# A two-layer AdaLN model: part of the second half's attention preparation moved into the first half's feed-forward

### Which function is being tuned?

```python
h = _layernorm(x, axis=-1) * (1 + ca) + sa          # the modulated state
x = x + ga * _L1_attn_ref(h, ...)

def _L1_attn_ref(x, ...):                           # x is the modulated state
    skip = x
    h = _layernorm(x, ln1_g, ln1_b)                 # a second layernorm, of the modulated state
    src2 = _diff_attn(h, Wq, Wk, Wv, lq1, lq2, lk1, lk2, Wo, bo)   # attention over the heads of one token
    conn = skip + src2
    h2 = _layernorm(conn, ln2_g, ln2_b)
    src3 = jax.nn.relu(h2 @ W1.T + b1) @ W2.T + b2  # 256 -> 1024 -> 256
    return conn + src3
```

### What does the change do?

There are two state buffers, `HB[0]` and `HB[1]`, one for each half, and the one that is not in use by a half's attention serves it as `area0`. VectorE works out, in 18 of the 32 steps of the first half's `mlp` (`LIGHT`), the pieces of three batches (`EARLY`) of the second half: the statistics of x, the modulated state in two steps, and its statistics. GpSimd takes their roots there (`early_root`). The second half's attention then has only the second normalization of those three batches to do, and the whole chain of batch 3. In both halves `r_in` has two buffers in place of four, and ScalarE waits for the low part of step n - 2 before it writes that of step n. Elsewhere `c.H1` becomes `H1`.

```diff
@@ -944,6 +944,7 @@
 
 
 FF = 1024
+EARLY = 3
 
...
     c.ff_ve = c.sb("ff_ve", [P, TJ], ctx=c.layer1)
     c.ff_rs = c.sb("ff_rs", [P, 2, TJ], ctx=c.layer1)
+
+    c.nx_stats = c.sb("nx_stats", [P, TJ, 6], ctx=c.layer1)
+    c.nx_mv = c.sb("nx_mv", [P, 2, EARLY, TJ, 2], ctx=c.layer1)
+    c.nx_ve = c.sb("nx_ve", [P, TJ], ctx=c.layer1)
+    c.nx_rs = c.sb("nx_rs", [P, 2, EARLY, TJ], ctx=c.layer1)
     c.ff_xhat = c.v_room[:, 0].rearrange("p (s t n) -> p s t n", s=2, t=TJ)
     c.ff_h_in = c.v_room[:, 1].rearrange("p (s k n) -> p s k n", s=2, k=KD)
 
...
@@ -974,11 +980,11 @@
     nc = c.nc
     c.phase = f"at{h}_"
     AREA, BY_ACT = TH * DM, 4
-    area0 = c.sb("area0", [P, AREA], ctx=own)
+    H1, area0 = c.HB[h], c.HB[1 - h][:].rearrange("p t n -> p (t n)")
     area1 = c.sb("area1", [P, 2 * AREA], ctx=own)
     area2 = c.sb("area2", [P, 2 * AREA], ctx=own)
-    tok = area0[:].rearrange("p (k t r g) -> p k t r g", k=KD, t=TJ, r=B)
-    OT = area0[:].rearrange("p (a r g j) -> p a r g j", a=H_, r=4, g=GB)
+    tok = area0.rearrange("p (k t r g) -> p k t r g", k=KD, t=TJ, r=B)
+    OT = area0.rearrange("p (a r g j) -> p a r g j", a=H_, r=4, g=GB)
...
@@ -1056,6 +1062,10 @@
         return h * GB + i + 1
 
     LN = [(0, 0), (1, 0), (0, 1), (1, 1), (0, 2), (1, 2), (0, 3), (1, 3)]
+
+    def counted(n):
+
+        return n + 1 if h == 0 else 8 + n - 2 * EARLY + 1
 
     with nc.Block() as block:
...
@@ -1416,41 +1426,63 @@
         def _(dve):
             order = Steps(dve, dve_order, h * 8)
 
-            def layernorm(n):
-                kind, b = LN[n]
-                if kind == 1:
-                    dve.wait_ge(h1_ready, h * B + b + 1)
-                src = [c.X[:, h * TH + (b * TJ + t), :] if kind == 0 else c.H1[:, b * TJ + t, :] for t in range(TJ)]
+            def first_norm(b):
+                n = LN.index((0, b))
+                src = [c.X[:, h * TH + (b * TJ + t), :] for t in range(TJ)]
+                dst = [H1[:, b * TJ + t, :] for t in range(TJ)]
                 for t in range(TJ):
-                    last = dve.bn_stats(stats[:, kind, t, :], src[t])
+                    last = dve.bn_stats(stats[:, 0, t, :], src[t])
                 dve.wait_ge(dve_order, order.did(last))
                 for t in range(TJ):
-                    last = dve.bn_aggr(mv[:, kind, t, :], stats[:, kind, t, :])
+                    last = dve.bn_aggr(mv[:, 0, t, :], stats[:, 0, t, :])
                 last.then_inc(stats_ready, 1)
-                if kind == 0:
-                    dst = [c.H1[:, b * TJ + t, :] for t in range(TJ)]
-                    dve.wait_ge(stats_ready, h * 8 + n + 1)
-                    for t in range(TJ):
-                        last = dve.scalar_tensor_tensor(dst[t], src[t], mv[:, kind, t, 0:1], c.rows1[:, b, 1, :],
-                                                        ALU.subtract, ALU.mult)
-                    last.then_inc(xn_ready, 1)
-                    dve.wait_ge(rstd_ready, h * 8 + n + 1)
-                    dve.wait_ge(xn_ready, h * B + b + 1)
-                    for t in range(TJ):
-                        last = dve.scalar_tensor_tensor(dst[t], dst[t], rs[:, kind, t:t + 1], c.rows1[:, b, 0, :],
-                                                        ALU.mult, ALU.add)
-                    last.then_inc(h1_ready, 1)
-                    return
-                dve.wait_ge(rstd_ready, h * 8 + n + 1)
+                dve.wait_ge(stats_ready, counted(n))
+                for t in range(TJ):
+                    last = dve.scalar_tensor_tensor(dst[t], src[t], mv[:, 0, t, 0:1], c.rows1[:, b, 1, :],
+                                                    ALU.subtract, ALU.mult)
+                last.then_inc(xn_ready, 1)
+                dve.wait_ge(rstd_ready, counted(n))
+                dve.wait_ge(xn_ready, (counted(n) + 1) // 2)
+                for t in range(TJ):
+                    last = dve.scalar_tensor_tensor(dst[t], dst[t], rs[:, 0, t:t + 1], c.rows1[:, b, 0, :],
+                                                    ALU.mult, ALU.add)
+                last.then_inc(h1_ready, 1)
+
+            def second_look(b):
+                n = LN.index((1, b))
+                dve.wait_ge(h1_ready, counted(n) // 2)
+                for t in range(TJ):
+                    last = dve.bn_stats(stats[:, 1, t, :], H1[:, b * TJ + t, :])
+                dve.wait_ge(dve_order, order.did(last))
+                for t in range(TJ):
+                    last = dve.bn_aggr(mv[:, 1, t, :], stats[:, 1, t, :])
+                last.then_inc(stats_ready, 1)
+
+            def second_norm(b):
+                early = h == 1 and b < EARLY
+                means, roots = (c.nx_mv[:, 1, b], c.nx_rs[:, 1, b]) if early else (mv[:, 1], rs[:, 1])
+                if not early:
+                    dve.wait_ge(rstd_ready, counted(LN.index((1, b))))
                 if b:
                     dve.wait_ge(tp_ready, h * 2 * B + 2 * b)
                 for t in range(TJ):
-                    last = dve.tensor_scalar(xhat[:, t, :], src[t], mv[:, kind, t, 0:1], rs[:, kind, t:t + 1],
+                    last = dve.tensor_scalar(xhat[:, t, :], H1[:, b * TJ + t, :], means[:, t, 0:1], roots[:, t:t + 1],
                                              ALU.subtract, ALU.mult)
                 last.then_inc(xhat_ready, 1)
 
-            for n in range(8):
-                layernorm(n)
+            if h == 0:
+                for b in range(B):
+                    first_norm(b)
+                    second_look(b)
+                    second_norm(b)
+            else:
+                second_norm(0)
+                first_norm(EARLY)
+                second_norm(1)
+                second_look(EARLY)
+                second_norm(2)
+                second_norm(EARLY)
+
             def scaled(out, in_):
                 return dve.tensor_scalar(out, in_, float(D_ ** -0.5), None, ALU.mult)
 
...
@@ -1543,12 +1575,13 @@
 
     w1 = c.sb("w1", [P, 2, KD, FF], F32R, ctx=own)
     w2 = c.sb("w2", [P, 2, MF, DM], F32R, ctx=own)
+    H1 = c.HB[h]
     w1_in, w2_in, b2 = c.w1_in, c.w2_in, c.b2
     b2_row = c.sb("b2_row", [P, 2, DM], F32R, ctx=own)
     pick_in, pick = c.sb("pick_in", [P, P], ctx=own), c.sb("pick", [P, P], F32R, ctx=own)
     stats, mv, ve, rs, xhat, h_in = c.ff_stats, c.ff_mv, c.ff_ve, c.ff_rs, c.ff_xhat, c.ff_h_in
     hT = c.sb("hT", [P, 2, 2, KD, TJ * P], F32R, ctx=own)
-    r_in = c.sb("r_in", [P, RING, TJ * P], ctx=own)
+    r_in = c.sb("r_in", [P, 2, TJ * P], ctx=own)
     rT = c.sb("rT", [P, RING, 2, TJ * P], F32R, ctx=own)
     tp = c.ps("tp", [P, KD, 512], ctx=own)
     f1 = c.ps("f1", [P, 2, 512], ctx=own)
...
+    LIGHT = [(0, 0), (0, 1), (0, 2), (0, 3), (0, 7), (1, 0), (1, 1), (1, 7), (2, 0), (2, 1), (2, 4), (2, 6), (2, 7),
+             (3, 0), (3, 1), (3, 4), (3, 5), (3, 6)]
 
     def nth(n):
 
...
+
+            def early_root(b, kind):
+                n = 2 * b + kind
+                pool.wait_ge(nx_seen, n + 1)
+                if n:
+                    pool.wait_ge(nx_root, n)
+                pool.tensor_scalar(c.nx_ve[:], c.nx_mv[:, kind, b, :, 1], EPS, None, ALU.add).then_inc(nx_pool, 1)
+                pool.wait_ge(nx_pool, n + 1)
+                pool.tensor_tensor(c.nx_rs[:, kind, b], c.nx_ve[:], c.mhalf[:, 0:TJ], ALU.pow).then_inc(nx_root, 1)
+
+            if h == 0:
+                early_root(0, 0)
+            root(2)
+            if h == 0:
+                early_root(0, 1)
+            root(3)
+            if h == 0:
+                for b in range(1, EARLY):
+                    for kind in range(2):
+                        early_root(b, kind)
 
...
+                if n >= 2:
+                    act.wait_ge(r_low, nth(n - 2))
                 col = COL["b1"] + m
                 act.activation(rT[:, n % RING, 0, :], f1[:, n % 2, :], ACT.Relu, bias=c.cols[:, col:col + 1])
-                act.activation(r_in[:, n % RING, :], f1[:, n % 2, :], ACT.Relu,
+                act.activation(r_in[:, n % 2, :], f1[:, n % 2, :], ACT.Relu,
                                bias=c.cols[:, col:col + 1]).then_inc(rT_ready, 1)
...
@@ -1707,11 +1767,44 @@
             def r_split(b, m):
                 n = b * MF + m
                 dve.wait_ge(rT_ready, nth(n))
-                low_part(dve, rT[:, n % RING, 1, :], r_in[:, n % RING, :], rT[:, n % RING, 0, :]).then_inc(r_low, 1)
+                low_part(dve, rT[:, n % RING, 1, :], r_in[:, n % 2, :], rT[:, n % RING, 0, :]).then_inc(r_low, 1)
+
+            def early(p):
+
+                b, piece = divmod(p, 6)
+                kind = piece // 4
+                xs = [c.X[:, TH + b * TJ + t, :] for t in range(TJ)]
+                hs = [c.HB[1][:, b * TJ + t, :] for t in range(TJ)]
+                if piece in (0, 4):
+                    if kind:
+                        dve.wait_ge(nx_done, b + 1)
+                    if 2 * b + kind:
+                        dve.wait_ge(nx_seen, 2 * b + kind)
+                    for t in range(TJ):
```

(52 more changed lines are left out.)

### What did one profiled run look like?

How to read it: one execution, slowest core, us unless ns; L and a number is a source line. 1 busy time by engine, 2 the same in 40 slices (tenths; PEclk the granted TensorE clock), 3 DMA queues, 4 the chain that set the end, 5 groups by cost and what they waited for, 6 DMA issues and landing times. The chain is left out here.

```text
span 1294.5 us, 24361 instructions
## 1 busy us (share of the span) xinstructions
PE 1056.7 (82%) x9655; PEld 915.2 (71%) x9656; DVE 810.9 (63%) x1476; ACT 669.9 (52%) x1095; POOL 380.2 (29%) x319
## 2 busy tenths in 40 slices
PE   5979996997993896766899589677689959489996
PEld 4658886996992475655799447465579959389996
DVE  5695664548648549975654664997665566635554
ACT  5573632433422556884555255688455535455553
POOL 1000001004004418990100141799010021045553
PEclk9899997998996997997899799799899975689998
DMA  8040002000000000011000000001100049344441
GB/s 281 1 137 1 1 1 102 1 1 1 1 1 1 1 9 28 27 46 34 1 1 1 1 0 9 27 27 44 37 1 1 1 177 375 132 144 141 136 134 50
DMA packets 45658, 68.42 MB, mean 53 GB/s; under 512 B 5793, under 2 KB 37298, under 8 KB 45428
## 3 DMA queue, kind: packets, MB, share of 16 engines
q1 hardware_dynamic: 39224, 45.39, 10.3%
q0 software_dynamic: 4992, 19.54, 4.7%
q10 hardware_dynamic: 1344, 2.11, 0.4%
HBM read 46.02 MB, written 17.73 MB: 49 GB/s over the span
## 5 line engine op out<-in xcount | busy, mean ns | idle before, releaser
L1190 ACT COPY at_area<-at_work 128x512 f32<-128x512 f32 (+1 forms) x136 | 91.3, 710 | 91.7 <-PE at_work L1298 38.2
L52 DVE TENSOR_TENSOR ml_rT<-ml_r_in,ml_rT 128x512 fp32r<-128x512 f32 x64 | 44.2, 690 | 91.7 <-ACT ml_r_in L1611 91.5
L1610 ACT ACTIVATE ml_rT<-ml_f,cols 128x512 fp32r<-128x512 f32 x64 | 44.3, 693 | 86.0 <-PE ml_f L47 86.0
L2198 PE MATMUL moe_up<-moe_hsT,moe_w_up 128*128 128x128 f32 x624 | 77.6, 279 | 0.0
L2198 PEld LDWEIGHTS moe_up<-moe_hsT,moe_w_up 128*128 128x128 f32 x624 | 74.5, 195 | 0.1
L2212 PE MATMUL moe_dn<-moe_w,moe_aT 128*128 x312 | 73.8, 380 | 0.0
L1338 PE MATMUL at_work<-l_k_room,at_area 32*32 32x128 f32 x2048 | 48.1, 294 | 30.4 <-DVE l_t_room L1475 28.1
L45 PE MATMUL ml_f<-ml_w,ml_rT 128*128 128x256 f32 x256 | 72.5, 283 | 0.0
L47 PE MATMUL ml_f<-ml_w,ml_rT 128*128 128x256 f32 x256 | 72.4, 283 | 0.0
L46 PE MATMUL ml_f<-ml_w,ml_rT 128*128 128x256 f32 x256 | 72.4, 283 | 0.0
L1298 PE MATMUL at_work<-w_qk,at_area 128*128 128x512 f32 x128 | 62.9, 648 | 10.9 <-ACT at_area L1186 10.9
(11 more groups left out here) (326 smaller groups left out, 3331.1 us busy)
## 6 DMA issues: line engine op xcount, KB each, us to landing
moe_w<-in_moe_w SPq DMA_DIRECT2D x16, 512.0 KB, 9.8
row_dram<-X SPq DMA_DIRECT2D x16, 512.0 KB, 5.2
l_k_room<-at_area SPq DMA_DIRECT2D x128, 32.0 KB, 1.8
row_dram<-moe_hrow SPq DMA_DIRECT2D x8, 512.0 KB, 7.7
X<-in_x SPq DMA_DIRECT2D x6, 512.0 KB, 10.0
rows<-mod_rows_dram SPq DMA_DIRECT2D x1, 3072.0 KB, 11.1
w_ffn<-in_w_ffn SPq DMA_DIRECT2D x1, 2048.0 KB, 15.7
l_k_room<-in_w SPq DMA_DIRECT2D x2, 1024.0 KB, 4.9
```

The costliest lines, as they stand in the source:

```text
L1190: return act.copy(out, in_)
L1610: act.activation(rT[:, n % RING, 0, :], f1[:, n % 2, :], ACT.Relu, bias=c.cols[:, col:col + 1])
L2198: last = pe.matmul(up[:, j % 2, m, :], w_up[:, j % 2, k, m * P:(m + 1) * P], hsT[:, j % 2, k, :], start=(k == 0), stop=(k == KD - 1))
```

### What were the times without the change?

| what | value |
|---|---|
| median of three runs | 1291.0 us (1287.4 to 1291.22) |
| the profiled execution, its own time | 1296.28 us |
| its span | 1294.5 us |
| PE busy | 1056.7 us (82%) |
| DVE busy | 810.9 us (63%) |
| ACT busy | 669.9 us (52%) |
| POOL busy | 380.2 us (29%) |

### What was expected?

TensorE was taken to bound the feed-forward and, after waiting for VectorE's first normalized tile, the second attention. Sum: 1291.0 - 8.7 (earlier start) + 0.5 (first slots) - 1.0 (clock), about 1281.8 us, between 1277.5 and 1285.0.

### Faster or slower?

The kernel now needs 0.83% less time.

The changed kernel takes 1280.67 us in the median (1279.01 to 1283.75), the kernel before 1289.79 us in the median of the runs beside it. The ratio is 0.9917, with a 95% interval of 0.9897 to 0.9937: faster by 0.8%, or 1289.79 x 0.0083 = 10.7 us, between 8.1 and 13.3. The profiled execution took 1280.53 us, with a span of 1278.8 us.

A forecast was written before the change was run, and what follows sets the result against it.

The forecast's parts named there:

- main step: Head of the second attention: with batch 0's whole chain replaced by the 1.38 us normalization, TensorE starts 8.7 us earlier.
- 0.5 us too much: First feed-forward: 0.5 us was added to the time for pieces in the slots near the stage's start.
- 1.0 us of gain that did not come: TensorE's first batch in the second attention: a faster clock after a shorter pause, counted as 1 us of a possible 3.2.
- TensorE sets the pace behind it: Second attention, from the first normalized tile on: TensorE is the slower engine, with later transposes 9.53 us apart.
- the chain of the fourth batch: Second attention: batch 3's own chain, about 7.2 us of VectorE work, hides under TensorE's first batch.
- The moved work costs nothing in the feed-forward: First feed-forward: 21.6 us of VectorE work fits as 18 pieces, at most 1.67 us each, under 2.13 us of idle time.
- The shorter ring: Feed-forward: two buffers in place of four suffice for the relu's output, since VectorE waits for ScalarE there.

### Why was the prediction right?

The prediction was 1281.8 us, between 1277.5 and 1285.0; it came out at 1280.67 us, 10.7 us under the kernel before by the ratio (8.1 to 13.3), where 9.2 had been forecast. Its main step held, and two small terms of its sum did not. They were 0.5 us too much and 1.0 us of gain that did not come, of opposite sign, so they partly cancel, and that is luck. The time is nearer to the forecast (1.1 us) than the gain is (1.5 us), because the forecast counted from 1291.0 us, the median of three runs, where six give 1289.79.

- **The cause: one chain ahead of TensorE's first tile.** A batch's chain is its two statistics and the modulated state between them. It was said that of all that VectorE does at the head of the second attention only batch 0's chain lies on the path, worth 8.7 us. It did: TensorE's pause between the stages fell from 14.63 to 5.97 us, by 8.66 us, and the stretch from VectorE's first instruction to the transposes of the heads from 52.63 to 43.73 us. With batch 0 alone prepared early the kernel took 1282.63 us, 0.9931 of the time before (8.9 us less), and the stretch 43.22 us; with batches 1 and 2 prepared early and not batch 0 it took 1291.86 us, ratio 1.0005. So the first chain out of three gives the gain, and two thirds of the moved work give none.
- **TensorE sets the pace behind it.** This held, but not batch by batch. The transposes of the last three batches are 9.54 and 9.53 us apart before and 9.53 and 9.51 us after, while VectorE takes 9.95 us for a batch that it prepares whole. It doesn't fall behind over four batches, because TensorE's first batch is longer: 12.66 us before, at a mean granted clock of 0.66, and 11.90 us with only batch 0 early, where the last tile was ready 1.2 us before it was asked for. An estimate from these rows: with a first batch of 9.53 us there, TensorE would have waited about 0.4 us for each of the three later tiles, 1.2 us in all. In the changed kernel the chain of the fourth batch, which stayed in the second attention, ran from 724.24 to 732.59 us, under TensorE's first batch (724.38 to 736.83), as forecast.
- **The moved work costs nothing in the feed-forward.** It was argued from 2.13 us of idle time in a step against pieces of at most 1.67 us. With all 18 pieces run early, and all of it done again in the second attention, the time was 1.0006 of the one before (0.9986 to 1.0025). The 0.5 us allowed for the first steps was a term too much: from VectorE's first relu split (the low part of a 128x512 tile) to its fourth it was 7.14 us with pieces (batch 0 alone early) and 7.14 us without (before). The rest of that stage took 96.86 to 96.88 us in six kernels with 0, 6, 12 or 18 pieces. The changed kernel's own first steps took 8.19 us, and so did those of the kernel with batches 1 and 2 early, which has no piece there: that microsecond goes with TensorE's granted clock, 0.73 and 0.72 in a window of 4 us there, against 1.00 in the kernel before.
- **The shorter ring costs nothing that can be measured.** Two buffers for the relu's output and nothing else of the change but the state buffers gave 1.0017 (0.9991 to 1.0042).
- **The clock gives next to nothing back: this step failed.** The prediction counted 1 us because TensorE's pause shrinks from about 15 to 6 us; the first batch became 0.2 us shorter. In the changed kernel the clock falls within the pause and stands at 0.50 when TensorE starts again:

```profile
718.00:720.00 2.00, 0.40 (x4) 1.00 0.00 0
720.00:722.00 2.00, 0.00 (x0) 1.00 0.00 0
722.00:724.00 2.00, 0.00 (x0) 0.58 0.01 4
724.00:726.00 2.00, 1.62 (x8) 0.50 0.04 8
...
730.00:732.00 2.00, 2.00 (x4) 0.50 0.00 0
732.00:734.00 2.00, 2.00 (x5) 0.86 0.00 0
```

  (windows of TensorE alone: us, busy time and records, granted clock, DMA share, GB/s.) The first batch took 12.66 us after the pause of 14.63 us and 12.45 us after that of 5.97; in three more kernels with a pause of 14.62 us (batches 1 and 2 early; all early and done again; nothing early) it took 11.56, 11.49 and 12.43 us, and with a pause of 5.96 us and batch 0 alone early 11.90. Its length varies by a microsecond, and not with the pause but with the granted clock in it: 0.73 for the 11.49 us, 0.66 for the 12.66.
- **Why the two profiles differ by more, 15.7 us.** The profiled execution of the kernel before was a long one, 1296.28 us against a median of 1289.79; that of the changed kernel, 1280.53 us, was not. 7.6 us of the difference arose ahead of the first feed-forward, where nothing was moved, and 4.3 us of them in two groups of TensorE's work at a different clock: the first batch of the first attention, 12.72 us at a granted clock of 0.66 before and 11.39 us at 0.73 after, and a group of output projections at its end, 10.16 us at 0.70 and 7.17 us at 1.00. With batch 0 alone early, and so with the new buffers, the same projections took 10.18 us at 0.70. The 2.75 us ahead of the first attention and the last 0.6 within it were not traced. That the buffers have a part in those isn't excluded by one profile of the kernel before; with the buffers and the shorter ring alone the kernel wasn't faster (1.0017).

Whether the 10.7 us hold some microsecond beyond the 8.7 of the pause stays open: the interval has 8.7 in it, and so does that of the run with batch 0 alone.

### What carries over to other kernels?

When a following engine sets the pace of a stage, look first for the work ahead of its first tile; here one batch's chain out of three gave the 8.7 us, and the other two are worth moving only where the margin (1.2 us at the last tile) would not hold. Such work was free here in a neighbouring stage, in pieces of at most 1.67 us against 2.13 us of idle time between two instructions that the bottleneck waits for; look at the gap of each step, not at the busy share. And compare two profiles stage by stage before giving their difference to a change: of 15.7 us here, 8.9 belonged to it.

### What did the runs show of the hardware?

A pause of 5.97 us of TensorE brings the same slow clock as one of 14.63 us: it stands at 0.50 (1.2 GHz) when work resumes, and what was saved in waiting is not saved in clock. Where the slow stretch ends varies between kernels and executions in which TensorE's instructions there are the same: in six profiles the second attention's first batch takes 11.49 to 12.66 us, and the first feed-forward from VectorE's first relu split to its fourth 6.74 to 8.19 us. The Trainium skill says the like ("TensorE: Matmul & The Clock Gate", Part 1: The HAM clock gate): the clock is judged in a rhythm that runs freely and doesn't start anew with the kernel, so that the point of the change differs from run to run. The profiles agree with it: from 7 to 11 us after VectorE began on the first feed-forward's weights the granted clock was 0.73 in the changed kernel and 1.00 in the kernel before. No run here shows the rhythm itself.
